# Expert layer of a decoder block: rows routed to the experts in tiles of 128 instead of every row through every expert

**Trace summary.** One profiled execution on the slowest core, in us unless ns is written; L12 is line 12 of the kernel. 1 busy time (PEld: TensorE's weight loads), 2 busy tenths in 40 slices (PEclk: granted clock), 3 DMA queues, 4 the chain that ended last, 5 costly groups with the idle time before them and its releaser, 6 DMA issues.

```text
span 1005.0 us, 22287 instructions
## 1 busy us (share of the span) xinstructions
PE 828.0 (82%) x7829; PEld 425.1 (42%) x7829; DVE 696.3 (69%) x1444; ACT 617.9 (61%) x1072; POOL 558.6 (56%) x753
## 2 busy tenths in 40 slices
PE   6656487888898888888988889888877889998892
PEld 3644233444344444434444444444433444444451
DVE  5569757777777887777777787776655655556644
ACT  3221113887787787777778778777775556666661
POOL 5776702656745755565564674622145466666664
PEclk9657566999999999999999999999999999999997
DMA  5000254152352353254245237312010211101001
GB/s 135 30 0 2 70 86 102 32 91 61 59 105 56 65 90 74 62 74 87 57 67 98 54 57 125 73 45 47 1 52 1 90 39 66 64 33 63 33 1 34
DMA packets 30361, 59.86 MB, mean 60 GB/s; under 512 B 4307, under 2 KB 14267, under 8 KB 30275
## 3 DMA queue, kind: packets, MB, share of 16 engines
q1 hardware_dynamic: 30274, 58.66, 27.4%
HBM read 45.13 MB, written 13.52 MB: 58 GB/s over the span
## 4 chain that ended last, share of the span: by engine, by line
PE 45%; DVE 18%; issue 14%; POOL 12%; ACT 3%; DVEq 3%; POOLq 2%; DMA 2%; SPq 1%; ACTq 0%
PE PS L1521 13%; PE PS L1488 11%; DVE mxs L1231 10%; POOL hlo L752 7%; PE PS L1347 4%; PE PS L1504 4%; PE PS L1349 3%; PE PS L1348 3%; PE PS L1360 2%; POOL wlo L744 1%; PE PS L1410 1%; DVE xe L1267 1%; POOL tsm L569 1%; DVEq L1234 1%; PE PS L1481 1%
## 5 line engine op out<-in xcount | busy, mean ns | idle before, releaser
L1231 DVE TENSOR_REDUCE mxs<-PS 128x1 f32<-128x481 f32 (+1 forms) x624 | 381.7, 651 | 123.3 <-PE PS L1488 113.1
L872 ACT ACTIVATE pr<-PS 128x800 f32<-128x800 f32 (+1 forms) x384 | 310.2, 837 | 94.9 <-PE PS L1504 93.2
L1488 PE MATMUL PS<-khi,qbd 64*128 64x481 f16 (+1 forms) x576 | 190.2, 382 | 64.0 <-DVE mxs L1231 60.4
L752 POOL TENSOR_TENSOR hlo<-hh,hhi 128x400 f16<-128x400 f32 x128 | 126.6, 998 | 96.0 <-ACT hhi L934 95.9
L1521 PE MATMUL PS<-pr,vs 128*18 128x200 f32 x3072 | 168.5, 337 | 1.6 <-issue 0.9
L1504 PE MATMUL PS<-qs,ks 57*128 57x200 f16 x1536 | 162.7, 250 | 6.2 <-ACT pr L872 6.2
L1281 DVE TENSOR_TENSOR hh<-sg,PS 128x400 f32<-128x400 f32 x128 | 72.4, 568 | 95.1 <-ACT sg L941 91.5
L662 POOL TENSOR_TENSOR xlo<-exact,xhi 128x512 f16<-128x512 f32 (+1 forms) x48 | 52.7, 1099 | 131.7 <-ACT exact L795 131.7
L1488 PEld LDWEIGHTS PS<-khi,qbd 64*128 64x128 f16 x576 | 52.0, 93 | 165.9 <-DVE mxs L1231 126.9
L671 POOL TENSOR_TENSOR klo<-exact,khi 128x361 f16<-128x361 f32 x64 | 55.8, 874 | 90.7 <-ACT exact L803 90.7
L1521 PEld LDWEIGHTS PS<-pr,vs 128*18 128x18 f32 x3072 | 71.1, 97 | 58.6 <-issue 26.0
(11 more groups left out here) (219 smaller groups left out, 1570.8 us busy)
## 6 DMA issues: line engine op xcount, KB each, us to landing
ks<-k_dram SPq DMA_DIRECT2D x192, 90.2 KB
ct<-in_ctx SPq DMA_DIRECT2D x16, 704.0 KB
k_dram<-khi SPq DMA_DIRECT2D x16, 361.0 KB, 2.9
k_dram<-klo SPq DMA_DIRECT2D x16, 361.0 KB, 3.5
cb<-comb SPq DMA_DIRECT2D x6, 800.0 KB, 4.3
wst<-in_L_ffn_Wg SPq DMA_DIRECT2D x8, 256.0 KB, 2.8
wst<-in_L_ffn_Wu SPq DMA_DIRECT2D x8, 256.0 KB, 3.2
wst<-in_L_ffn_Wd SPq DMA_DIRECT2D x8, 256.0 KB, 4.2
```

The source lines that it names most:

```text
L752: nc.gpsimd.tensor_tensor(hlo[i % HS][:, :], hh[i % HS][:, :], hhi[i % HS][:, :], ALU.subtract)\
L872: nc.scalar.activation(pr[u % 4][0:w, :, :, :].rearrange("p g h q -> p g (h q)"), score[h][0:w], ACT.Exp, scale=SCALE).then_inc(exp_done, 1)
L1231: nc.vector.reduce_max(mxs[s][:, tile, c:c + 1], mxp[unit_slot(s, unit)][:, 0:CHW[c]], AXL.X)\
L1488: nc.tensor.matmul(dst, rows, khi[s][half, keys], start=True, stop=True).then_inc(mx_filled, 1)
```

**Timings so far.**

| | us |
|---|---|
| time, median of 3 (lowest, highest) | 1010.27 (1008.44, 1010.70) |
| the profiled execution: its time | 1006.73 |
| its span in the trace | 1005.0 |
| busy: TensorE, VectorE, ScalarE, GpSimd | 828.0, 696.3, 617.9, 558.6 |
| the chain that ended last: TensorE, VectorE, issue, GpSimd | 45%, 18%, 14%, 12% |
| granted TensorE clock, mean | 0.936 |

**Computes.**

```python
logits = flat_x @ Wr
top_vals, top_idx = jax.lax.top_k(logits, TOP_K)
rw = jax.nn.softmax(top_vals.astype(jnp.float32), axis=-1).astype(x.dtype)
combine = jnp.sum(rw[..., None] * jax.nn.one_hot(top_idx, NUM_EXPERTS, dtype=x.dtype), axis=1)
g = jnp.einsum('nc,ech->neh', flat_x, Wg)
u = jnp.einsum('nc,ech->neh', flat_x, Wu)
h = jax.nn.silu(g) * u
eo = jnp.einsum('neh,ehc->nec', h, Wd) * DEPTH_SCALE
out = jnp.einsum('ne,nec->nc', combine, eo)
```

**Patch.** The tokens' two choices become rows. For each of two groups (the first 12 batches, the last 4) VectorE ranks the experts, and matmuls with a triangular and an all-ones matrix count each row's place within its expert; every expert begins at a multiple of 128. GpSimd scatters each token's row, as two fp16 halves, to two slots of a buffer in HBM by indirect DMAs (24 and 8 of them, 100 rows each). A group has a fixed number of tiles of 128 slots, 26 and 14. For each of these 40 tiles its rows are loaded and turned by matmuls, and the weights of its expert, both halves (128 partitions x 6,144 bytes), are copied from a resident array in SBUF to one of four buffers in SBUF, by a DMA whose source is chosen by a value that SyncE reads from SBUF. Gate and up take 24 matmuls of 128 columns a tile, and down takes 12. A tile's output is stored to HBM, gathered back by 32 indirect DMAs, and weighted and added by VectorE. The weights are all split on GpSimd within the attention phases, 8 experts in 8 phases. The first group's routing moves from the last phase to the one before it.

```diff
+    XS = 4
+    LAG = 2
+    EARLY = TB - 1
+    SPLIT = EARLY * BPB
+    BLOCKS = (slice(0, SPLIT), slice(SPLIT, B))
+    SIZES = (SPLIT, B - SPLIT)
+    SLOTS = [(2 * N * n + E * (P - 1)) // P for n in SIZES]
+    FULL = [-(-N * n // P) for n in SIZES]
+    TILES = [(g, i) for g in range(2) for i in range(SLOTS[g])]
+    NT = len(TILES)
+    RESIDENT = E - 2
...
+    def staged(batch):
+
+        if not isinstance(batch[0], int):
+            return num(batch) - 2
+        p = num(batch)
+        return p - 2 if 2 <= p < 2 + RESIDENT else p - (B - 3) + RESIDENT if B - 3 <= p < B - 1 else None
...
+    PE_AT = {0: "Y", 3: "G", 5: "O", 8: "X", 10: "L", 13: "P"}
+    ACT_AT = {3: "G", 8: "X", 9: "B", 11: "E"}
+    DVE_AT = {0: "Y", 5: "O", 7: "N", 10: "L", 12: "R", 13: "P"}
+    POOL_AT = {0: "Y", 6: "N", 9: "B"}
+    SCATTER_FROM = 14
+    GATHER_FROM = SLOTS[0] + LAG + 1
...
+    rows_dram = [nc.dram_tensor(f"rows_dram{g}", (P * SLOTS[g], 2 * D), F16, kind="Internal").ap() for g in range(2)]
+    eo_dram = [nc.dram_tensor(f"eo_dram{g}", (P * SLOTS[g], D), F32, kind="Internal").ap() for g in range(2)]
...
+            def load_expert(e):
+                if not isinstance(e, int) or e > 0:
+                    sp.wait_ge(w_split, 3 * e)
...
+                if staged(batch) is not None:
+                    load_expert(staged(batch))
...
+            def load_rows(i):
+
+                g, k = TILES[i]
+                if k == 0:
+                    sp.wait_ge(rows_out[g], 16 * 2 * SIZES[g])
+                if i >= XS:
+                    sp.wait_ge(rows_turned, i - XS + 1)
+                sp.dma_start(xt[i % XS][:, :], rows_dram[g][P * k:P * k + P, :]).then_inc(xt_in[i % XS], 16)
+
+            def load_weights(i):
+
+                if i == 0:
+                    sp.wait_ge(w_split, 3 * E)
+                    sp.wait_ge(qs_done, B)
+                if i == HS - 1:
+                    sp.wait_ge(pv_done, KT * B)
+                if i >= HS:
+                    sp.wait_ge(d_done, i - HS + 1)
+                e = sp.value_load(expert_of[0:1, i:i + 1], min_val=0, max_val=E - 1)
+                sp.dma_start(wcur[i % HS][:, :, :, :].rearrange("p a i h -> p (a i h)"),
+                             W_all[:, bass.ds(e, 1)].rearrange("p o a i h -> p (o a i h)")).then_inc(w_in[i % HS], 16)
+
+            def store_rows(i):
+
+                g, k = TILES[i]
+                sp.wait_ge(eo_copied, i + 1)
+                sp.dma_start(eo_dram[g][P * k:P * k + P, :], eo[i % HS][:, :]).then_inc(eo_stored[i % HS], 16)
+
+            sp.wait_ge(scored, STEPS * (B - 1))
+            for i in range(XS):
+                load_rows(i)
+            for i in range(2):
+                load_weights(i)
+            for i in range(XS, XS + LAG):
+                load_rows(i)
+            for i in range(NT + LAG):
+                if i + XS + LAG < NT:
+                    load_rows(i + XS + LAG)
+                if i + LAG < NT:
+                    load_weights(i + LAG)
+                if i >= LAG:
...
+            def low_rows(k):
+
+                g = k == EARLY
+                pool.wait_ge(rows_hi, k + 1)
+                rows, at = (XB1[:, :, :], slice(SPLIT, B)) if g else (XB0[:, block_at(k), :], block_at(k))
...
+            def scatter(g, b, c):
+
+                n = b - SPLIT * g
+                rows = XB1[:, n, :] if g else XB0[:, n, :]
+                nc.gpsimd.indirect_dma_start(out=rows_dram[g][:, :],
+                                             out_offset=bass.IndirectOffsetOnAxis(ap=slot[:, c, b:b + 1], axis=0),
+                                             in_=rows, in_offset=None).then_inc(rows_out[g], 16)
+
+            def gather(g, b, c):
+
+                nc.gpsimd.indirect_dma_start(out=G[:, b, c, :], out_offset=None, in_=eo_dram[g][:, :],
+                                             in_offset=bass.IndirectOffsetOnAxis(ap=slot[:, c, b:b + 1], axis=0))\
+                  .then_inc(gathered[b // BPB], 16)
+
+            def split_weights(e):
+
+                pool.wait_ge(wst_in, 16 * 3 * (e + 1))
+                for i in range(3):
+                    dst = W_all[:, e] if isinstance(e, int) else W_all[:, bass.ds(e, 1)].rearrange("p o a i h -> p (o a) i h")
+                    nc.gpsimd.tensor_copy(dst[:, 0, i, :], wst[:, i, :])
+                    pool.drain()
+                    nc.gpsimd.tensor_tensor(dst[:, 1, i, :], wst[:, i, :], dst[:, 0, i, :], ALU.subtract).then_inc(w_split, 1)
...
+            def low_hidden(i):
+
+                pool.wait_ge(hhi_done, i + 1)
                 nc.gpsimd.tensor_tensor(hlo[i % HS][:, :], hh[i % HS][:, :], hhi[i % HS][:, :], ALU.subtract)\
                   .then_inc(hlo_done, 1)
...
+            routed = [(b, c) for b in range(SPLIT, B) for c in range(2)]
+            back = [(b, c) for b in range(SPLIT) for c in range(2)]
+            for i in range(NT):
+                low_hidden(i)
+                if POOL_AT.get(i) == "Y":
+                    gate_values(last_batch)
+                if POOL_AT.get(i) == "N":
+                    token_moments(2 + 2 * TB, BLOCKS[1])
+                if POOL_AT.get(i) == "B":
+                    low_rows(EARLY)
+                k = i - SCATTER_FROM
+                if k == 0:
+                    pool.wait_ge(rows_lo, TB)
+                    pool.wait_ge(placed, 2)
+                if 0 <= k < len(routed):
+                    scatter(1, *routed[k])
+                k = i - GATHER_FROM
+                if k == 0:
+                    for j in range(HS):
+                        pool.wait_ge(eo_stored[j], 16 * len(range(j, SLOTS[0], HS)))
+                if 0 <= k:
+                    for b, c in back[2 * k:2 * k + 2]:
+                        gather(0, b, c)
+            for b, c in back[2 * (NT - GATHER_FROM):]:
+                gather(0, b, c)
+            for j in range(HS):
+                pool.wait_ge(eo_stored[j], 16 * len(range(j, NT, HS)))
+            for b, c in routed:
+                gather(1, b, c)
+            for k in range(TB):
+                token_moments(3 + 2 * TB + k, block_at(k))
...
+            def silu(i):
+
+                act.wait_ge(gate_filled, i + 1)
+                if i >= 2:
+                    act.wait_ge(h_done, i - 1)
+                nc.scalar.activation(sg[i % 2][:, :], PS[:, 2 * (i % 2), :], ACT.Silu).then_inc(silu_done, 1)
...
+            def high_hidden(i):
+
+                act.wait_ge(h_done, i + 1)
+                if i >= HS:
+                    act.wait_ge(d_done, i - HS + 1)
...
+            def copy_out(i):
+
+                act.wait_ge(d_done, i + 1)
+                if i >= HS:
+                    act.wait_ge(eo_stored[i % HS], 16 * (i // HS))
+                nc.scalar.activation(eo[i % HS][:, :], PS[:, 5, D * (i % HS):D * (i % HS) + D], ACT.Copy).then_inc(eo_copied, 1)
+
+            for i in range(2):
+                split_rows(i)
+            for i in range(NT):
+                silu(i)
+                if i + 2 < NT:
+                    split_rows(i + 2)
+                high_hidden(i)
+                if i >= LAG:
+                    copy_out(i - LAG)
+                if ACT_AT.get(i) == "G":
+                    read_work("G0", last_batch)
+                if ACT_AT.get(i) == "X":
+                    src = final.filled(act, "x2T")
+                    nc.scalar.activation(X2T[:, 0:TW], src[:, 0:TW], ACT.Copy).then_inc(final.reader("x2T"), 1)
+                if ACT_AT.get(i) == "B":
+                    high_rows(EARLY)
+                if ACT_AT.get(i) == "E":
+                    exponentials(1)
+            for i in range(NT - LAG, NT):
...
+            def place_rows(g, src, reader):
+
+                blk, n, full, tiles = BLOCKS[g], SIZES[g], FULL[g], SLOTS[g]
+                if g == 0:
+                    dve.wait_ge(routing_consts, 1)
+                shape = [N, E, full]
+                nc.vector.tensor_tensor(over[:, :, 0:full], src[0:N, n * E:n * E + E].unsqueeze(2).to_broadcast(shape),
+                                        hundreds[:, 0:full].unsqueeze(1).to_broadcast(shape), ALU.is_gt)
+                dve.drain()
+                nc.vector.reduce_sum(tiles_of[:, :], over[:, :, 0:full], AXL.X)
+                dve.drain()
+                nc.vector.tensor_tensor(behind[:, :, :], before[:, :, :], repeat(tiles_of[:, :], N, E), ALU.mult)
+                dve.drain()
+                nc.vector.reduce_sum(base[:, :], behind[:, :, :], AXL.X)
+                dve.drain()
+                nc.vector.scalar_tensor_tensor(place[:, 0:n, :], repeat(base[:, :], N, n), float(P),
+                                               src[0:N, 0:n * E].rearrange("p (b e) -> p b e", b=n), ALU.mult, ALU.add)\
+                  .then_inc(reader, 1)
+                shape = [1, tiles, E - 1]
+                nc.vector.tensor_tensor(passed[0:1, 0:tiles, :], tile_no[0:1, 0:tiles].unsqueeze(2).to_broadcast(shape),
```

(170 more changed lines are left out.)

595 lines of the change are left out of this document (168 added, 427 removed).

**After the run.** The edit saved 2.5% of the run time.

| | before | changed |
|---|---|---|
| time, median (lowest, highest), us | 1009.36 (1007.79, 1010.70) | 983.09 (981.17, 987.94) |
| the profiled execution: span | 1005.0 | 980.2 |
| last copy of attention values (VectorE) | 737.3 | 753.1 |
| first matmul of the expert stage | 739.0 | 771.8 |
| last matmul of the expert stage ends | 986.4 | 941.9 |

The change makes the kernel faster: the ratio is 0.9748, with an interval of 0.9708 to 0.9788. The spans differ by 24.8 us, and the table's points split that into four parts: the attention ends 15.8 us later, the wait from there to the first expert matmul grows from 1.7 to 18.7 us (17.0 more), the expert stage, from its first matmul to the end of its last, falls from 247.4 to 170.1 us (77.3 less), and the tail behind it grows from 18.6 to 38.3 us (19.7 more).

A forecast was written before the change was run, and what follows sets the result against it. TensorE bound the old stage, the weights' copy the new: 232 us become 172, 60 saved. Given back were 8 for routing, 7 for gathers, 10 in the tail and 10 in attention, leaving 25 saved: 985 us, range 945 to 1022.

The forecast's parts named there:

- The tile's pace: Expert stage: the weights' copy bounds two tiles, 5.3 us plus about 3.3 us of matmuls, 4.3 us a tile, 172 us for all.
- The 15 us inside the stage: Expert stage, given back: some 8 us for the last group's ranking and placing, 7 us for gathers between the last tiles' low halves.
- Matmuls of 128 columns: TensorE in the expert stage: 54 to at most 98 ns each, 38 a tile, so 2.1 to 3.7 us a tile.
- The stage before: Expert stage of the kernel before: 128 units of nine matmuls at 1.81 us each, 232 us that the change removes.
- The wait for the first rows: Before the first tile: no term for the first group's scatters; GpSimd's gathers were counted only among and after the last tiles.
- The attention: Attention loop: 10 us given back, as GpSimd, busy 317.5 of 600 us, takes on the weights' splits; TensorE's 517.3 still lead.
- The tail: After the last tile: 10 us given back, as the output goes through HBM and eight gathers follow that tile.
- The rival: Expert stage: copies slow each other, indirect DMAs hold GpSimd 2 us; 5.2 us a tile, 1036 us; chance of slower 0.26.

**Why the prediction was right, and which of its terms were not.**

**The main cause.** The kernel became faster because the expert stage fell by 77.3 us, from 247.4 to 170.1: 40 tiles of 38 matmuls with 128 columns replace 128 units of nine with 400, and TensorE's busy time in the stage fell from 214.6 to 105.2 us. Of the gain 52.5 us were given back: 15.8 in the attention, 17.0 in a wait for the first rows, 19.7 in the tail. The forecast, 25 us saved and 985 us, was met by 983.09, but by luck, through terms that cancel: it had the stage save 45 us and 20 given back outside it.

**The tile's pace: right.** The prediction said that the copy of the weights bounds a tile, since it is issued when the down product of two tiles before has ended: 5.3 us for the copy and 3.3 us for a burst of matmuls make 8.6 us for two tiles, 4.3 a tile. In one pair of tiles that the trace shows, the copy took 4.58 us from its issue to the start of its tile and the burst 2.28, and 1.03 us passed from the burst to the issue, which the prediction had left out: 7.9 us, or 3.95 a tile. That copy landed after 4.5 us. With the median of 3.8 the same loop would take 7.1 us, an estimate of 3.6 a tile; the measured median from tile to tile is 3.75. With the copies left out from the fifth tile on, the median fell to 2.35 us (2.1 where TensorE is busy throughout) and the time by 42.7 us, to 940.42. With copies of half the size the time fell by 26.3 us.

**The 15 us inside the stage.** The prediction added 8 us for ranking and placing of the last (second) group and 7 us for gathers between the last tiles' low halves, neither worked out from a row. The first is seen in part: over the seven steps where that routing stands between the tiles, the tiles took 31.1 us, 4.4 a step, and 29.5 us even with the copies left out. Besides, SyncE stood 9.2 us at the wait for the second group's scatters, with no copy issued, and 12.7 us passed between two tiles' products; with that wait taken away the kernel took 981.20 us, no clear change. The gathers cost little: the last 11 tiles start 4.1 us apart, where the mean outside the gap is 4.0.

**Matmuls of 128 columns: mostly too dear.** The prediction put them between 54 and 98 ns and took 3.3 us for the burst between two copies. They start 55.7 ns apart (883.81 to 885.87 us for 37 steps), each with a weight load of its own, and the burst took 2.28 us. The Trainium skill, "TensorE: Matmul & The Clock Gate", section "Back-to-back issue gap", gives about 81 ns for a sustained stream at 128 columns and about 56 ns for an isolated one. This trace shows the second figure in a sustained stream, and the measurement decides. Left out of the prediction was the clock. TensorE rests between the bursts, and in 12 of the 40 tiles matmuls ran at the lower clock level (1.2 GHz), about 107 ns apart (771.99 to 772.95 us for 9 steps); with the copies left out, or half as long, its matmuls were busy for 96.5 us of the stage instead of 105.2.

**The stage before: too cheap.** From the 1.81 us of its middle units the prediction made 232 us. From first to last matmul it was 247.4, and its beginning ran slower than the middle: from 750 to 775 us TensorE had 110 matmuls, against 248 in 50 us later.

**The wait for the first rows: missed.** This is the step of the prediction that failed. It counted GpSimd's gathers, but not the 24 scatters ahead of the first tile. The slots were known at 714.8 us, but on GpSimd the scatters come behind the next batch's queries, the last split of weights and the rows' low halves. They start at 730.5 us, take 1.29 us each, and the last lands at 765 us; the attention's last values were copied at 753.1. With 12 of them left out the first tile began 14.6 us earlier and the kernel took 970.52 us.

**The attention: too cheap, and wrong in cause.** The prediction gave 10 us, and 15.8 were lost; it is near only by chance, since it feared the splits of six experts on GpSimd within the loop. Up to the copy of the 13th batch's values the changed kernel lost 0.7 us. The loss comes later: 2.6 us in the next phase, 19.3 in the one into which the first group's routing moved, and 6.7 came back in the last. In that phase TensorE waited 5.3 us and 2.4 us for maxima behind VectorE's ranking and placing, and its granted clock fell to 0.50 in two stretches after it had idled (0.68 over the phase, 1.00 in the same phase before). Which share each has stays open. With the ranking moved behind the maxima the phase took 46.0 us instead of 48.0, with it left out 44.3, and the kernel 981.11 and 983.11 us. But with the phase unchanged it once took 45.4 us, at a clock of 0.77. So some 2.6 us go with the clock alone, and the ranking's part lies between 1 and 4, as far as these runs show. Both runs began the stage 4 to 5 us earlier and lost that within it, with TensorE's matmuls busy for 3 to 5 us longer at a lower clock; whether that is the cause is not settled.

**The tail: half the size.** The prediction said 10 us more, with eight gathers behind the last tile, and it was 19.7. In the chain of waits, GpSimd issues 12 gathers after the last tile's low half, until 956.8 us, 14.9 us behind the last matmul. Only then come the moments that the layer norm needs (tsm), for the four blocks one after another:

```profile
942.59 1.15 POOL G L799
...
955.77 1.00 POOL G L799
956.80 0.22 POOL tsm L603
...
974.79 1.07 POOLq L255
```

**The rival** was copies that slow each other and indirect DMAs of 2 us: 5.2 us a tile and 1036 us. An indirect DMA took 1.30 us with the step to the next. The copies landed after 3.6 to 5.9 us, median 3.8; whether they slow each other no run isolates, but that spread is within the pace measured.

**What to carry to other kernels.**

When a small buffer ring feeds each step, cost the loop of waits (issue, landing, one burst of work, the release of the buffer) rather than the transfer's bytes or TensorE's columns; here that loop gave 3.6 to 3.95 us a tile where TensorE needs 2.1. If the loop leaves an engine idle, price its clock too: TensorE's matmuls took 105.2 us in the stage with the copies and 96.5 without. When work moves to rows picked by index, count every indirect DMA on the queue that issues it and place the first and the last batch of them on the path: the wait behind 24 scatters and the tail with its 12 gathers gave back 36.7 of the 52.5 us here. Removing a visible gap need not pay: with the 9.2 us wait taken out, the tiles around it lay further apart and the stage took 170 us as before. And look at a stretch that the edit leaves alone before reading a few microseconds: the same phase took 45.4 to 48.3 us here.

**What the runs showed of the hardware.**

A copy within SBUF of 768 KB landed in 3.8 us and one of 384 KB in 2.7 us. An indirect DMA of 100 rows held GpSimd for 0.99 us (scatter) or 1.00 us (gather), plus 0.30 us to the next. Matmuls of 128 columns with a weight load each started 55.7 ns apart at a granted clock of 1.00 and about 107 ns apart at 0.50. One phase with the same instructions took 48.0 us at a mean granted clock of 0.68 and 45.4 us at 0.77. VectorE's ranking operations on 768 elements took 0.95 us in the changed kernel; one took 1.75 us where the ranking ran beside a GpSimd that was busy for 3.9 of 4 us, a coincidence that no run isolates.
